# A gather loop on GpSimd: the source columns copied one at a time, behind each gather

**Profiler page.** The page is one execution under the profiler, slowest core; times in us unless marked ns, Lnnn a source line. Parts: engine busy times, 40 slices in busy tenths (PEclk is TensorE's granted clock), DMA queues, the critical chain, the costliest instruction groups (busy, mean ns, idle before and its releaser), DMA issues. The chain is left out here.

```text
span 3241.2 us, 46157 instructions
## 1 busy us (share of the span) xinstructions
PE 2101.7 (65%) x12432; PEld 1767.2 (55%) x12433; DVE 1940.3 (60%) x5386; ACT 861.5 (27%) x2271; POOL 1820.6 (56%) x2025
## 2 busy tenths in 40 slices
PE   3775666566666656666665666666342899999990
PEld 2454444445444444554444444454232899999990
DVE  6555555655655555556555655565784566656655
ACT  1222111111111111111111111111342445545540
POOL 1007777777777777777777777777276222222110
PEclk7987888877788888777788888877555899999995
DMA  1333333333333333333333333334354322222117
GB/s 43 114 110 100 105 105 105 106 103 105 106 105 106 106 103 106 106 105 105 106 105 103 105 106 106 106 105 102 106 150 119 89 72 70 73 71 69 45 42 237
DMA packets 163652, 326.51 MB, mean 101 GB/s; under 512 B 41487, under 2 KB 95742, under 8 KB 163628
## 3 DMA queue, kind: packets, MB, share of 16 engines
q0 software_dynamic: 98560, 256.53, 28.9%
q1 hardware_dynamic: 45528, 50.33, 5.1%
q10 hardware_dynamic: 19540, 19.40, 1.9%
HBM read 278.03 MB, written 47.99 MB: 101 GB/s over the span
## 5 line engine op out<-in xcount | busy, mean ns | idle before, releaser
L626 POOL DMA_INDIRECT rows<-proj_table,idx x1568 | 1491.9, 951 | 485.3 <-issue 483.8
L670 PE MATMUL banks<-weighed,onehot 128*128 128x264 f32 x3136 | 1113.4, 516 | 764.4 <-DVE weighed L741 764.4
L670 PEld LDWEIGHTS banks<-weighed,onehot 128*128 128x128 f32 x3136 | 756.1, 252 | 946.9 <-issue 791.8
L845 ACT ACTIVATE banks<-score,neg_bound 128x32 f32<-128x32 f32 x392 | 114.1, 291 | 1624.9 <-DVE score L734 1624.9
L731 DVE TENSOR_TENSOR raw_score<-rows,target 128x32 f32<-128x32 f32 x392 | 75.4, 192 | 767.6 <-DMA rows<-proj_table,idx 767.6
L741 DVE TENSOR_TENSOR weighed<-rows,banks 128x1024 f32<-128x1024 f32 x392 | 473.2, 1207 | 0.0
L1441 POOL DMA_INDIRECT results_by_token<-yrow,goes_to x104 | 109.5, 1052 | 475.6 <-DVE yrow L1389 349.2
L707 DVE TENSOR_TENSOR onehot<-banks,key_tab 128x512 f32<-128x512 f32 x397 | 269.4, 679 | 0.0
L1328 ACT ACTIVATE hid<-banks,params 128x256 f32<-128x256 f32 x416 | 198.0, 478 | 265.3 <-PE banks L1284 258.8
L1377 DVE TENSOR_TENSOR hidl<-hid,hidh 128x256 fp32r<-128x256 f32 x416 | 169.8, 424 | 147.8 <-ACT hidh L1322 147.6
L1284 PE MATMUL banks<-f_xth,w1h 128*128 128x256 f32 x832 | 235.8, 283 | 27.2 <-ACT hid L1328 14.7
(11 more groups left out here) (236 smaller groups left out, 3041.6 us busy)
## 6 DMA issues: line engine op xcount, KB each, us to landing
rows<-proj_table,idx POOLq DMA_INDIRECT x1568
w_raw<-in_L_ffn_W_dram POOLq DMA_DIRECT2D x16, 1024.0 KB
xrow<-tokens_by_expert SPq DMA_DIRECT2D x106, 128.5 KB, 2.1
c_y<-results_by_token SPq DMA_DIRECT2D x10, 1120.0 KB
proj_table<-trow ACTq DMA_DIRECT2D x50, 128.9 KB
xin<-in_x_dram SPq DMA_DIRECT2D x50, 125.0 KB
skip_rows<-srow ACTq DMA_DIRECT2D x50, 125.0 KB
r_skin<-skip_rows SPq DMA_DIRECT2D x10, 625.0 KB
```

Source lines behind the costliest of these rows:

```text
L626: nc.gpsimd.indirect_dma_start(rows[k][:, i, :], None, table, bass.IndirectOffsetOnAxis(ap=idx[pair][:, col:col + 1], axis=0)).then_inc(ga ...
L670: mm = nc.tensor.matmul(acc_bank[u // 2 % 2][:, 0:ROW], onehot[u][:, i, :], weighed[:, k * SET + i, :], start=(u % 2 == 0 and i == 0), sto ...
L845: nc.scalar.activation(factor[u % 2], score[k][:], ACT.Exp, bias=m["neg_bound"][:]).then_inc(factor_ready[k], 1)
```

**Timings so far.**

| what | before |
|---|---|
| median of three runs | 3244.45 us (3243.97 to 3246.21) |
| the profiled execution's own time | 3242.83 us |
| its span in the trace | 3241.2 us |
| busy share of PE / DVE / ACT / POOL | 65% / 60% / 27% / 56% |
| first and last gather of the edge loop begin at | 247.7 and 2263.0 us |
| indirect gathers in the edge loop | 1568, 1491.9 us busy |
| copies of source columns | 196, 39.5 us busy |

**Task.**

```python
x = x + gnn(layernorm(x), src, dst)        # 6250 nodes, 8 heads of 32
    # proj = (x @ Wp.T);  s = leaky_relu(scores_src[src] + scores_trg[dst])
    # attn = exp(s - max) / segment_sum(exp(s - max), dst)
    # out  = segment_sum(proj[src] * attn, dst) + x @ Wskip.T + bias, then elu
x = x + moe(layernorm(x))                  # 8 experts, top 2, hidden 1024
```

**Patch.** Each set now has an index tile of its own (eight tiles of four columns in place of four tiles of eight). Behind each gather of a set, GpSimd copies one column for the set that comes next; the four columns of a round's first set are copied at the head of the loop's body. Each set's first gather waits until its four columns have been copied, with a count of four for each set.

```diff
--- before.py
+++ after.py
@@ -559,7 +559,7 @@
         def tiles(name, shape, dt=F32, n=BUF):
             return [sb(f"{name}{k}", shape, dt) for k in range(n)]
 
-        idx, rows = tiles("idx", [P, 2 * SET], I32, n=ROUND // 2), tiles("rows", [P, SET, ROW])
+        idx, rows = tiles("idx", [P, SET], I32, n=ROUND), tiles("rows", [P, SET, ROW])
         onehot, onehot_t = tiles("onehot", [P, SET, P], n=ROUND), tiles("onehot_t", [P, SET * P], BF16)
         onehot16 = [o[:].bitcast(BF16).rearrange("p s (e half) -> p s e half", half=2)[:, :, :, 1] for o in onehot]
         ident16 = sb("ident16", [P, P], BF16)
@@ -608,26 +608,26 @@
         def _(pool):
             def body(c, it, w):
                 at = counts(pool, c, 2)
-                one_more = value_of(pool, c + 1)
-
-                def sources(pair):
-                    nc.gpsimd.tensor_copy(idx[pair][:], m["src_tab"][:, bass.ds(ROUND * SET * it + pair * 2 * SET, 2 * SET)]
-                                          ).then_inc(idx_ready[pair], 1)
-
-                sources(0)
+
+                every = [value_of(pool, SET * (2 * c + q + 1)) for q in range(2)]
+
+                def source(u, i):
+                    nc.gpsimd.tensor_copy(idx[u][:, i:i + 1], m["src_tab"][:, bass.ds(ROUND * SET * it + u * SET + i, 1)]
+                                          ).then_inc(idx_ready[u % BUF], 1)
+
+                for i in range(SET):
+                    source(0, i)
                 for u in range(ROUND):
-                    k, pair = u % BUF, u // 2
+                    k = u % BUF
                     pool.wait_ge(begun, 1)
-                    if u % 2 == 0:
-                        pool.wait_ge(idx_ready[pair], one_more)
+                    pool.wait_ge(idx_ready[k], every[u // BUF])
                     pool.wait_ge(weigh_done[k], at(u))
                     for i in range(SET):
-                        col = u % 2 * SET + i
                         nc.gpsimd.indirect_dma_start(
                             rows[k][:, i, :], None, table,
-                            bass.IndirectOffsetOnAxis(ap=idx[pair][:, col:col + 1], axis=0)).then_inc(gathered[k], 16)
-                    if u % 2 == 0 and u + 2 < ROUND:
-                        sources(pair + 1)
+                            bass.IndirectOffsetOnAxis(ap=idx[u][:, i:i + 1], axis=0)).then_inc(gathered[k], 16)
+                        if u + 1 < ROUND:
+                            source(u + 1, i)
 
             def forget_gathers(w):
                 used = value_of(pool, 2 * IT * (w + 1) + 1)
```

**Forecast.** GpSimd's gathers were taken to bound the edge loop. Per round, 4.9, 1.7 and 0.6 us less 0.24 us gave about 7.0 us, 340 us in 49 rounds, lowered to +325 us: 3570 us, range 3440 to 3615.

**Outcome.** Change in run time: +10.5%.

| what | before | after |
|---|---|---|
| median (8 runs each) | 3244.93 us | 3586.29 us |
| lowest to highest | 3243.97 to 3246.26 us | 3584.37 to 3587.72 us |
| span of the profiled execution | 3241.2 us | 3579.1 us |
| first to last gather of the edge loop, by their starts | 247.7 to 2263.0, 2015.3 us | 247.9 to 2598.2, 2350.3 us |

The change made the kernel slower by a ratio of 1.105 (95% interval 1.1038 to 1.1062), which is 341 us. The edge loop alone grew by 2350.3 - 2015.3 = 335.0 us; what follows it starts later by as much and is hardly changed (980.9 us from the last gather to the end of the span, 978.2 before).

The account below looks back on a forecast made before the run.

Parts of the forecast that it names:

- GpSimd bounds the edge loop: Edge loop, 246 to 2263 us: GpSimd's 1568 gathers of 951 ns set the pace; time added between two gathers moves its end.
- a gather which waits for a copy just ahead of it costs 0.70 us more: First gather of each set: 7 gathers a round newly pay 0.70 us for waiting, 4.9 us a round.
- The doubt that the idle time might belong to the loop's branch: Round's start: 0.78 us is branch and registers, one-column copies vanish in gaps, time about 3240 us; chance within 0.2% 0.03.
- a copy which nobody waits for yet costs 0.08 us: Between gathers: most of its 0.20 us falls into the issue gap; 21 copies at 0.08 us, 1.7 us a round.
- three more copies at a round's start cost 0.2 us each: Head of each round on GpSimd: three more copies of some 0.2 us, 0.6 us a round.
- a copy of one column is shorter than one of eight: GpSimd's index copies: one column may be a little shorter than eight, so 340 us was lowered to +325 us.

**Why the prediction was right.**

The cause of the loss: in the changed kernel the last column of a set's indices is copied directly ahead of the gather that needs all four, so in 343 places (seven sets of each of 49 rounds) GpSimd stands idle for 0.77 us behind the copy, in place of the 0.15 us behind a copy that nobody waits for yet. Copying every column one gather earlier, so that a set's first gather no longer waits for the copy directly ahead of it, brought the kernel from 341 us above the original to 112.5 us above it. The other third is the price of 1372 more copies on the engine that sets the pace, with some pauses that grew longer.

- That GpSimd bounds the edge loop, so that each addition between gathers moves the end: right. The loop from first to last gather grew by 335.0 us, and VectorE's wait for gathered rows by 325 us (767.6 to 1092.7).
- That a gather which waits for a copy just ahead of it costs 0.70 us more, and that each set would pay it: right. It was read from the one place of the original where this already happened, the start of a round (1.93 us from gather to gather instead of 1.25). In the changed kernel a set's first gather comes 1.94 us behind the one before it, 0.69 us over 1.25, which in 343 places is 237 us; forecast were 240 (4.9 us in each of 49 rounds). The doubt that the idle time might belong to the loop's branch fell: with a copy of four columns behind each set's last gather it is there in the middle of a round as well, and with the same copy behind the set's first gather it is gone. The two kernels differ by 228.8 us, some 20 us of them in rare pauses of 2 us; the rest is 0.61 us for each of 343 copies, where the forecast's two prices are 0.62 us apart (0.70 and 0.08).
- That a copy which nobody waits for yet costs 0.08 us: right. Such gathers follow each other in 1.32 us in place of 1.25, 0.07 us more. With 196 copies added in places where nothing waits for them, the kernel took 15.4 us more (95% interval 9 to 20), 0.08 us each. With all 1372 added and, inside a round, no first gather waiting for the copy directly ahead of it, it took 112.5 us more, again 0.08 us each; some 17 us at the rounds' starts and 12 us of pauses are in that, and without them it is 0.07 us.
- That three more copies at a round's start cost 0.2 us each: too dear. Four of them take 0.54 us together where one takes 0.20, so the three cost 0.34 us a round and not 0.6, 17 us in all and not 29.
- That a copy of one column is shorter than one of eight, for which 15 us were taken off: hardly. The means are 197 and 202 ns. With the full 340 us the forecast would have been 3585, and 3586.29 was measured; but the agreement is partly luck, because a term was missing that about made up for the dear copies: 14 pauses of about 2 us in the loop where the original had three, some 20 us.

The profile's own sum agrees. 237 us for the waiting gathers, 1029 other copies at 0.07 us less the 147 such copies of the original (62 us), 17 us at the rounds' starts and 20 us of pauses make 336 us, against the 335.0 by which the loop grew.

The Trainium skill gives the rule on its page "GPSIMD Engine Reference", section 2.1 "Instruction dispatch": an instruction's completion holds back what waits on its semaphore, but not the next instruction on the same engine. The trace agrees with both halves: four copies that don't wait for each other take 0.54 us together where one takes 0.20, and a gather that does wait starts 0.77 us after the copy's recorded end. The Trainium skill's page "Perfetto Trace Analysis", under "GPSIMD Engine Instruction", puts the spreading of the semaphore's update behind the end that the profiler records. That fits with a wait that is all idle time behind a finished copy; the runs here show the length of the idle time, not what it consists of.

**What to carry to other kernels.**

On an engine that sets the pace, count the instructions between a small producer and the consumer on the same engine that waits for it: with none between them the wait stood open for 0.6 us each time, and one gather of 0.97 us between them was enough to hide it. Spreading one copy into many to hide them in the gaps costs 0.07 to 0.08 us apiece here and hides nothing that the single copy, issued early, didn't hide already. Look for a place in the old trace where the new order already occurs, even once a round: its spacing from start to start prices the change.

**What the runs showed of the hardware.**

Idle time put down to "issue" can be a wait for the engine's own last result. In the changed kernel the trace gives this list of waits on GpSimd (waiter, releaser, us in total, times, longest):

```profile
POOL rows L626 <- issue: 528.0, 1553, 2.1
...
POOL rows L626 <- POOL idx L615: 3.2, 15, 1.0
```

All 343 gathers that by the experiments waited for the copy directly ahead of them are under "issue": the copy had ended by its record when their idle time began. Only 15 gathers and 3.2 us are under the copy's name, and of these only the loop's very first is the first of a set. The spacing of the gathers showed the wait, the list of releasers did not.

Unexpected was a pause of about 2 us that comes back at a fixed distance. One from the timeline of the changed kernel:

```profile
1196.18 0.19 POOL L615 COPY idx<-src_tab 128x1 int32 x1
1198.34 0.96 POOL L626 DMA_INDIRECT rows<-proj_table,idx  x1 [1.97 <-issue]
```

And one from the timeline of the kernel with the copies one gather further ahead:

```profile
1245.15 0.20 POOL L615 COPY idx<-src_tab 128x1 int32 x1
1247.32 0.96 POOL L627 DMA_INDIRECT rows<-proj_table,idx  x1 [1.97 <-issue]
```

In the changed kernel's loop there are 14 such pauses, 156 us apart, which is 3.25 rounds or 104 gathers. In the kernel before there are three, 535 us or 13 rounds apart, four times as many gathers. With the four-column copy behind the last gather there are 14, and with the same copy behind the first gather three; with the copies one gather ahead three are full and eleven come as idle times of 1.25 to 1.36 us. Wherever a pause is full, it stands before the second gather of a set whose first gather had just waited for a fresh copy; the three of the kernel before are all at a round's start. So it looks as if something recurs every 104 gathers and mostly disappears, unless the engine has just run dry in a wait. That is inferred from counts and places alone; where it goes otherwise, and what it is, stays open. It is worth some 20 of the 341 us.
